# Last attention step of layer two: exponents first, sums later, value bias in x, mask copies on ScalarE

**Trace summary.** The page is one execution under the profiler, slowest core; times in us unless marked ns, Lnnn a source line. Parts: engine busy times, 40 slices in busy tenths (PEclk is TensorE's granted clock), DMA queues, the critical chain, the costliest instruction groups (busy, mean ns, idle before and its releaser), DMA issues.

```text
span 1330.1 us, 25484 instructions
## 1 busy us (share of the span) xinstructions
PE 1229.5 (92%) x8927; PEld 635.5 (48%) x8927; DVE 1039.8 (78%) x2290; ACT 871.5 (66%) x1054; POOL 618.5 (47%) x355
## 2 busy tenths in 40 slices
PE   7859989999999999979999978999999999998987
PEld 4535634444544545535666541344444444445543
DVE  4317889999999994259999858888888888885776
ACT  2316756676677667546777356398898898985513
POOL 2212203223364040008999418277777777776600
PEclk9979989999999999998999985599999999998998
DMA  5688887676565521103666679053443443400000
GB/s 157 222 245 271 260 237 154 160 185 141 141 155 119 97 38 67 40 1 125 194 212 213 181 199 207 1 96 71 94 94 71 96 93 71 97 1 25 1 0 17
DMA packets 102125, 161.26 MB, mean 121 GB/s; under 512 B 9680, under 2 KB 58576, under 8 KB 101504
## 3 DMA queue, kind: packets, MB, share of 16 engines
q1 hardware_dynamic: 100528, 158.40, 46.9%
q10 hardware_dynamic: 1488, 1.42, 0.4%
HBM read 114.60 MB, written 45.18 MB: 120 GB/s over the span
## 4 chain that ended last, share of the span: by engine, by line
PE 72%; DVE 9%; issue 7%; ACT 5%; SPq 3%; DMA 2%; POOL 1%; POOLq 0%; ACTq 0%; DVEq 0%
PE PS L605 17%; PE PS L558 16%; PE PS L589 15%; PE PS L306 6%; PE PS L315 6%; PE PS L1011 2%; ACT Pz L727 2%; DVE Pz L648 1%; PE PS L582 1%; SPq L294 1%; PE PS L437 1%; ACT Pz L725 1%; SPq L495 1%; PE PS L872 1%; DMA Pz<-in_ctxT 1%
## 5 line engine op out<-in xcount | busy, mean ns | idle before, releaser
L727 ACT ACTIVATE Pz<-PS 128x1024 f32<-128x1024 f32 x488 | 475.9, 1021 | 162.2 <-PE PS L589 156.8
L558 PE MATMUL PS<-Kz,Qz 96*128 96x512 bf16 x1024 | 371.1, 403 | 23.7 <-DMA Qz<-q_parts 10.6
L648 DVE CUSTOM_DVE_ANT_0 Pz<-PS,Tz 128x512 bf16<-128x512 f32 x512 | 334.3, 690 | 50.3 <-PE PS L558 48.7
L745 POOL TENSOR_TENSOR Pz<-Pz 128x1024 int32<-128x1024 int32 x128 | 303.4, 2371 | 129.6 <-ACT Pz L727 129.2
L589 PE MATMUL PS<-Qz,Kz 99*128 99x256 bf16 x2048 | 316.0, 275 | 9.9 <-ACT Pz L725 3.0
L645 DVE TENSOR_REDUCE mx<-PS 128x1 f32<-128x512 f32 x448 | 289.6, 687 | 13.9 <-PE PS L558 13.3
L605 PE MATMUL PS<-Pz,Vz 128*17 128x256 f32 x4096 | 272.9, 384 | 2.6 <-POOL Pz L745 2.4
L589 PEld LDWEIGHTS PS<-Qz,Kz 99*128 99x128 bf16 x2048 | 189.8, 98 | 130.1 <-issue 41.9
L558 PEld LDWEIGHTS PS<-Kz,Qz 96*128 96x128 bf16 x1024 | 99.7, 98 | 185.7 <-DVE mx L648 74.3
L605 PEld LDWEIGHTS PS<-Pz,Vz 128*17 128x17 f32 x4096 | 94.4, 97 | 145.1 <-issue 77.4
L384 POOL TENSOR_TENSOR Pz<-Pz 128x512 bf16<-128x512 f32 x64 | 73.3, 1163 | 140.8 <-ACT Pz L346 140.7
(11 more groups left out here) (226 smaller groups left out, 1332.6 us busy)
## 6 DMA issues: line engine op xcount, KB each, us to landing
k_parts<-Pz SPq DMA_DIRECT2D x192, 128.0 KB
Kz<-k_parts SPq DMA_DIRECT2D x64, 384.0 KB, 4.8
v_ones<-Pz SPq DMA_DIRECT2D x32, 544.0 KB, 5.0
Vz<-v_ones SPq DMA_DIRECT2D x64, 272.0 KB, 6.1
Pz<-in_ctxT SPq DMA_DIRECT2D x32, 512.0 KB, 4.0
Kz<-k_parts SPq DMA_DIRECT2D x64, 256.0 KB, 5.6
Kz<-k_parts SPq DMA_DIRECT2D x64, 128.0 KB, 5.9
Pz<-in_mask_pieces SPq DMA_DIRECT2D x16, 512.0 KB, 7.0
```

The lines of the kernel that those rows point to most:

```text
L558: e.matmul(PS[:, unit_bank(L, k, u) if bank is None else bank, :], Qz[0:ROWS, o:o + 128], Kz[b][0:ROWS, hh, c * CH:c * CH + CH], start=Tru ...
L648: e.tensor_tensor_reduce(junk[:, u % 3, :], ps, masks[:, tt, c * CH:c * CH + CH], 1.0, LOWEST, ALU.add, ALU.max, to).then_inc(sem("at_seen ...
L727: m = e.activation(probs(i), PS[:, 2 * (i % 2):2 * (i % 2) + 2, :].rearrange("p a n -> p (a n)"), ACT.Exp)
L745: e.tensor_tensor(to, to, shown[:, i // 2:i // 2 + 1, :].broadcast_to([128, HG, T]), ALU.mult)\
```

**Old kernel.**

| | us |
|---|---|
| time, median of 3 runs | 1332.96 (1328.48 to 1334.24) |
| profiled execution: its time, its span | 1332.1, 1330.1 |
| PE busy | 1229.5 (92%) |
| VectorE busy | 1039.8 (78%) |
| ScalarE busy | 871.5 (66%) |
| GpSimd busy | 618.5 (47%) |
| last values matmuls of the step before the last | 1202.65 |
| last values matmuls of the last step | 1261.42 |

**Reference program.**

```python
def _L1_xattn_ref(query, key, value, mask, Wq, bq, Wk, bk, Wv, bv, Wo, bo):
    ...
    V = value @ Wv.T + bv
    ...
    energy = jnp.where(mask == 0, jnp.float32(-1e+20), energy)
    attention = jax.nn.softmax(energy, axis=-1)
    x = jnp.einsum('bhqk,bhkd->bhqd', attention, V)
    x = x.transpose(0, 2, 1, 3).reshape(b, -1, D_MODEL)
    return x @ Wo.T + bo

# the recurrence behind it: pp does not depend on the data
    ww = time_first + pp
    p = jnp.maximum(pp, ww)
    e1 = jnp.exp(pp - p)
    e2 = jnp.exp(ww - p)
    ...
    ww2 = time_decay + pp
    p2 = jnp.maximum(pp, ww2)
    e1b = jnp.exp(pp - p2)
    e2b = jnp.exp(ww2 - p2)
```

**Change tried.** The decay exponents are made in one piece ahead of the first normalised part instead of between the parts, with the per-column values as broadcast operands of a two-tensor add. In the second layer the sums begin in turn 4 instead of 1, and the rows in turn 7 instead of 5. The value bias is no longer added to each part: its product with the output weights is made before the attention by four matmuls and added to the output bias row, which is added to x. The widening of the inverted denominators becomes a reduction over an axis of one element. ScalarE copies the masks in the last step as it does in the others.

```diff
 def masked_by_act(k, i):
 
-    return i % 2 == 1 and i % 8 != 1 and k < STEPS - 1
+    return i % 2 == 1 and i % 8 != 1
...
-            if 1 <= j < 9:
-                (fin_pe_sums, fin_pe_spread)[(j - 1) % 2](e, L, (j - 1) // 2)
-            if 5 <= j:
-                for g, r in FIN_ROWS[2 * (j - 5):2 * (j - 5) + 2]:
+            first, rows = (4, 7) if L else (1, 5)
+            if first <= j < first + 8:
+                (fin_pe_sums, fin_pe_spread)[(j - first) % 2](e, L, (j - first) // 2)
+            if rows <= j:
+                for g, r in FIN_ROWS[2 * (j - rows):2 * (j - rows) + 2]:
                     fin_pe_rows(e, L, g, r)
...
-            e.tensor_copy(zwide[:, 0:hi - lo].rearrange("p (a m) -> p a m", m=32),
-                          zr[:, 0:w].unsqueeze(2).broadcast_to([128, w, 32])).then_inc(sem("fin_zwide"), 1)
-            if L == 1 and n < KC + 1:
-                tm_dve_exponents(e, 2 * n)
+            e.tensor_reduce(zwide[:, 0:hi - lo].rearrange("p (a m) -> p a m", m=32),
+                            zr[:, 0:w].unsqueeze(2).unsqueeze(3).broadcast_to([128, w, 32, 1]), AX.X, ALU.max)\
+                .then_inc(sem("fin_zwide"), 1)
             e.wait_ge(sem("fin_zb"), len(FIN_PARTS) * L + n + 1)
             o = OT[:, g, lo:hi]
-            i_ = e.tensor_tensor(o, o, PS[:, 7, 0:hi - lo], ALU.mult)
+            e.tensor_tensor(o, o, PS[:, 7, 0:hi - lo], ALU.mult).then_inc(sem("fin_o"), 1)
+
+        def fin_dve_early(e, L):
             if L == 1:
-                link(e, i_)
-                i_ = e.tensor_scalar(o, o, col(CBV + g), None, ALU.add)
-            i_.then_inc(sem("fin_o"), 1)
-            if L == 1 and n < KC + 1:
-                tm_dve_exponents(e, 2 * n + 1)
-
-        def fin_dve_early(e, L):
+                for n in range(3 * KC):
+                    tm_dve_exponents(e, n)
             for n in range(4):
                 fin_dve_part(e, L, n)
...
-                step(e.tensor_scalar(dpb[:, c, :], zeros, col(CDP + c), None, ALU.add))
+                step(e.tensor_tensor(dpb[:, c, :], zeros, col(CDP + c).broadcast_to([128, T]), ALU.add))
...
-                step(e.tensor_scalar(ww[:, c, :], pp[:, c, 0:T], col(ct + c), None, ALU.add))
+                step(e.tensor_tensor(ww[:, c, :], pp[:, c, 0:T], col(ct + c).broadcast_to([128, T]), ALU.add))
...
             dve.wait_ge(sem("ln_norm"), 4 * RT)
+            dve.wait_ge(sem("bv_ps"), 1)
+            link(dve, dve.tensor_tensor(bo_row, bo_row, PS[:, 5, 0:D], ALU.add))
...
             q_pe(pe, 1, 3)
+            pe.wait_ge(sem("ld_wo1"), 64)
+            pe.wait_ge(sem("mix_r"), RT // 2)
+            for g in range(NG):
+                m = pe.matmul(PS[:, 5, 0:D], col(CBV + g).broadcast_to([128, 128]), wo_pad[:, g, :],
+                              start=(g == 0), stop=(g == NG - 1))
+            m.then_inc(sem("bv_ps"), 1)
```

**Forecast.** TensorE was taken to set the pace in layer two's last attention step, with ScalarE bounding masked turns after the change. The terms -7 + 1.5 - 0.4 + 0.5 were given as about -6 us, so 1327.0 us, range 1321.5 to 1333.5.

**Outcome.** Change in run time: +0.84%.

The changed kernel took 1340.87 us (median of 4, 1340.74 to 1344.05) against 1332.1 us (1328.48 to 1334.24): a ratio of 1.0084 over the single runs, 95% interval 1.0060 to 1.0109 (the quotient of the two medians is 1.0066). It is slower by 0.7 to 0.8%, where a gain of 6 us was forecast, and the time lies above the forecast range of 1321.5 to 1333.5 us.

What follows compares the result with a forecast made beforehand.

Steps and rivals of the forecast that it cites:

- The stop vanishes: At TensorE's second block of column sums in layer two's last attention step: its 3.04 us wait goes, saving about 5.2 us.
- Length of the turns: Layer two's last step: 11 turns near 3.0 us, three of 3.6 to 4.1, decay exponentials 2.2; about 51.7 us, 7 less.
- Worth of the mask copies: Last step: ScalarE's 12 copies of 1.03 us hold masked turns to 2.97 us; TensorE loses some 0.44 us a turn.
- The end: After the last values: VectorE's decay work starts near 1242, needs some 14 us, ends 1 to 2 us after them.
- The bias and its matmuls: Dropped bias add saves 0.4 us at the step's end; four matmuls and one add before the layer cost 0 to 2.
- The sum: Whole kernel: -7 + 1.5 - 0.4 + 0.5, given as about -6 us, so 1327.0 us.
- The rival given for a slower kernel: Last step: ScalarE bound turns starve TensorE, its clock drops, late decay eats the gain; 1336 us; chance of slower 0.09.

**Why the prediction was wrong.**

**The main cause.** The exponents of the decay factors, 25 short VectorE instructions ahead of the first normalisation, took 23.0 us, because six of them were each held for most of a GpSimd mask product of 2.4 us, 12.0 us together (a hold: the VectorE instruction, begun beside one of GpSimd, ends only when that one does). TensorE stood 8.3 us for the denominators behind them, ScalarE 10.8 us, and TensorE then ran at half clock; the last step took 68.5 us instead of 58.8. With one operand moved to PSUM, so that no exponent instruction reads two tensors from SBUF, the same steps in the same place took 10.9 us, the stop was gone, and the kernel took 1329.36 us instead of 1340.87. The Trainium skill states it in "SBUF — State Buffer", section "Who interferes with whom": a VectorE instruction with two SBUF inputs contends with a GpSimd instruction that reads SBUF, one with at most one, outside the two-port modes, doesn't. The traces agree: the maximum of two tensors took 2.47 us beside GpSimd's product and 0.43 us in the stop, and 0.42 us beside GpSimd with one tensor in PSUM. The same page of the Trainium skill lets an addition with one tensor input contend where it runs in a two-port mode. The traces agree as to the hold, and show no mode: the old form of the exponents' add took 2.54 us beside GpSimd and 0.35 alone.

**"The stop vanishes."** This is the step that failed. It was argued from the order of the work, exponents before sums and no bias add, and never sized: the exponents' 25 instructions were not added up, and the holds, which stood in the trace of the kernel before, weren't counted. There one one-tensor add of the exponents took 2.50 us beside GpSimd, and the same add 0.35 us in a pause of GpSimd:

```profile
1211.02 2.37 POOL L745 TENSOR_TENSOR Pz<-Pz 128x1024 int32<-128x1024 int32 x1 [0.83 <-ACT Pz L727]
1211.03 2.50 DVE L1333 TENSOR_SCALAR Kz<-Kz,cols 128x256 f32<-128x256 f32 x1
...
1217.16 0.35 DVE L1333 TENSOR_SCALAR Kz<-Kz,cols 128x256 f32<-128x256 f32 x1
```

In one piece without holds they end 1.5 us before the sums of turn 4; with 12 us of holds they end 10 us after those sums. The kernel before with the exponents ahead alone, in their old forms and with early sums, took 1339.88 us against 1331.62 and had a stop of 10.35 us. So the exponents put ahead, with the holds in them, cause the loss, and neither the new instruction form nor the later sums are needed for it.

**Length of the turns.** 51.7 us was forecast for the step, from one values block to the last. It nearly holds where the stop is away: with the exponents off the second SBUF operand it was 52.6 us (1202.69 to 1255.31). The terms named in the forecast (11 turns near 3.0 us, three of 3.6 to 4.1 and 2.2 us of decay exponentials) cover 14 of the 16 turns and come to some 47 us. In the kernel without the holds nine turns took 2.8 to 3.5 us, four 3.7 to 4.2, the one with the decay exponentials 5.0, and two took 2.42 and 2.04 us.

**Worth of the mask copies.** Nearly nothing was the implied answer, as ScalarE's 2.97 us a turn sets the pace in place of TensorE. With the masks on TensorE again the changed kernel took 1342.84 us against 1340.87 (ratio to before 1.0080 against 1.0084), and the kernel without the holds 1329.75 against 1329.36 (0.9994 against 0.9979).

**The end.** The mechanism was right, the size too small. VectorE's decay work was forecast to start near 1242 us, to need 14 us and to end 1 to 2 us behind the last values. With the exponents unheld VectorE started it at 1243.2 us and needed 15.8 us, held three times in it, and so ended at 1259.0, 3.7 us after the last values matmuls began (1255.31). The way from the last copy to the recurrence took 14.7 us against 11.5 before, 3.2 us with the dropped bias add already in it: a wait of 2.23 us and projection rows at half clock, 1.91 us instead of 1.13. One turn earlier sums took that way back to 11.3 us but lengthened the step by 1.5 us, and the kernel gained nothing (1329.02 us).

**The bias and its matmuls.** Four matmuls of 1.89 us together before the layer were forecast to hide. The trace has them ahead of a wait of TensorE for a transfer, 9.28 us long against 10.64 us before, which agrees. The time at which TensorE starts on the first row maxima of the layer (L569) can't settle it: 841.93 to 845.12 us in the profiles of the six kernels with these matmuls, 843.71 and 841.64 us in the two without, so a cost within this scatter of 3.5 us was not measured.

**The sum.** The terms forecast, -7, +1.5, -0.4 and +0.5, come to -5.4 us, which was rounded to -6. With the stop gone, the step gave 6.6 us (58.76 to 52.15), and the way to the recurrence took 3.2 back where 1.1 was forecast; the step also began 0.5 us later in this profile, and what follows took 0.8 us more. The medians differ by 2.3 us. So even with the stop gone the change is within 0.5%. Which parts of the change give the 6.6 us was not taken apart, save that the mask copies give next to none. The rival given for a slower kernel, 1336 us by a lower clock and a late decay, named both a lower clock and the late decay, but took the clock to fall because short turns leave TensorE idle; it fell after the stop, to 0.53, while in the kernel without the stop the short turns ran at 1.00.

**What to carry to other kernels.**

Before a batch of short VectorE instructions is put ahead of something that another engine waits for, add it up at the durations it has beside a busy GpSimd: one hold is up to nearly a whole GpSimd instruction, here over five times the instruction's own length. Look in the trace for one line with two durations; where an instruction reads two tensors from SBUF, one of them can be put in PSUM, as it was here. And when work is moved within an engine's program, check both its readers: here the first spread waited in one place, ScalarE's fixed exponentials in the other.

**What the runs showed that was not expected.**

- A hold ends with the GpSimd instruction: 2.47 and 2.62 us exponents ended 0.27 and 0.28 us after it. Of the ten instructions with two tensor inputs that began from 1204.50 to 1218.93 us, while GpSimd was busy almost without pause (2.4 us in a turn of 2.9), six were held. The four that weren't began in a pause between two products (as at 1215.05 us, with the next product at 1215.29) or, at 1218.47 us, together with one. With GpSimd idle in the stop, none was held.
- The scan with both tensors in SBUF was held too (2.72 us, 0.75 alone), and ran at 0.76 us with one of them in PSUM. The reduction used to widen (0.69 us for 512 elements) was never held, where the copy it replaced took 0.43 or 1.8 us.
- The lower TensorE clock came behind single waits of TensorE, of 3.04 us before and of 8.31 us after, but not behind each. A wait of 1.53 us in the kernel after was followed by values matmuls of 1.85 us. In the kernel with one exponent operand in PSUM a wait of 1.52 us at the same place, and one of 2.40 us ahead of the last values, were followed by values matmuls of 1.06 us, at full speed.
